# Four-layer GNN: the backward carry of new embeddings moves from stages g and j into h and k, stages b and e are joined to their neighbours, and d's x_dst gets a PSUM bank

## The chip, the cores and the metric

The kernel runs on one core of one Trainium2 chip. The metric is device time in microseconds; the median of three runs stands for a kernel. One further execution is profiled, and all rows below come from that one.

## The reference

There are 100,000 nodes of 64 features and 25,000 edges, sorted by destination (`dst`); the edges are drawn at random, so `src` is scattered. Four message-passing layers follow each other, each with a residual and a layer norm:

```python
x = _layernorm(x + _L0_gnn_ref(x, ..., src, dst))          # cosine gate, sum of src_diff[src] * gate per dst
x = _layernorm(x + _L1_gnn_ref(x, edge_attr_2, ...))       # softmax over each dst, first half of the edges and nodes
x = _layernorm(x + _L2_gnn_ref(x, edge_index, ...))        # attention with 4 heads and self loops
x = _layernorm(x + _L3_gnn_ref(x, edge_index, ...))        # max over each dst of relu([x_i, x_j - x_i] @ W1 + b1) @ W2 + b2
...
# layer 3 (_L2_gnn_ref)
logits = leaky_relu(a_src[src] + a_dst[dst], 0.2)
alpha = softmax of logits over each dst
out = segment_sum(x[src] * alpha[:, :, None], dst).mean(axis=1) + bias
# layer 4 (_L3_gnn_ref)
h = relu(concatenate([x_i, x_j - x_i]) @ W1 + b1)
out = segment_max(h @ W2 + b2, dst)      # 0 where a node has no edge
```

## The kernel before

The edges are cut into 25 **tiles** of 1024 (`NS = 25`, `SE = 1024`); a tile holds two halves of 64 features on 128 partitions and 512 columns. Because the edges are sorted, sums and maxima per destination are scans along the columns, with masks `SAME` and `MORE` at the borders of runs. One row per edge is kept in a DRAM table per layer (`table[0]` to `table[3]`); the row that ends a run holds the node's state. A source state is read with an indirect gather by POOL (128 rows each, eight per tile, four in tile 0: 196 in a stage). The destination's state needs no gather: the last edge of the run has it, and a backward scan over `MORE` carries it to the other edges of the run, into the resident tile set `XD`; source states lie in `XS`. Both are feature-major, so rows from DRAM are transposed by PE into a PSUM bank first.

The program is a sequence of stages, each a block with a barrier at its end:

- **su** setup, and the first gathers (`EARLY` tiles); **a** gathers both ends of all edges, sums per node, fills `table[0]`; **b** the scale of layer 1; **c** layer 1's gates, messages and embeddings.
- **d** layer 2, first half: the backward scan over `XD`, source gathers, z of both ends and their moments, logits; **e** moments to one shift; **f** softmax of one row; **g** layer 2's messages and embeddings.
- **h** layer 3, first half: backward scan, gathers, logits of four heads; **i** softmax; **j** messages of four heads and embeddings.
- **k** layer 4: 25 backward scans (L1809), gathers into `XS` (L1788), then per tile the **stream** (two matmuls, the maximum scan L1826, the norm), and indirect scatters of the embeddings into the output (L1794).

In g and j the tile's new embedding, just stored to a table, is also transposed (`back_pe`, L524) and masked (`back_dve`, L613) into `XD`, so that the scans of h and k find it there. In g the residual is added by PE: `norm_pe_sum` accumulates the centred sum `F` and the centred `XD` into one bank (L567, L568). In j `keep @ XD` (L1752) makes the own state with the self loop for the residual, and `XS - XD` (`diff`, L1715) is scaled by four weights that ACT copies from PSUM into two kept buffers (`KEPT`).

98 **node tiles** of 1024 nodes, each a load, transposes, norm, square, scale and store, pass over the nodes that no edge touches. They have no dependence on the edges and ride in the slots of c (13), d (37) and h (48). `paced` lays them out: a slot holds the stages of node tiles of different age; every second slot also holds a stage of the edge tile ("own"), so an edge tile has two slots. `does` and `lent` choose which slots hold a node tile. Within a slot each engine's instructions are merged by the numbers that the stages `yield`. Two tiles alternate in buffers, indexed by `par`; `P0` to `P7` are the PSUM banks, `W[par][i]` work tiles.

## Time and profile before

| | us |
|---|---|
| runs (three) | 2334.34, 2335.55, 2336.32 |
| median | 2335.55 |
| profiled execution | 2332.22 |
| span within it | 2330.4 |

The stages end, by the last barrier of each in the trace, at (length in brackets): su 54.0; a 535.4 (481.4); b 538.3 (2.9); c 814.5 (276.1); d 1089.9 (275.4); e 1099.4 (9.5); f 1123.8 (24.4); g 1277.1 (153.3); h 1543.1 (266.0); i 1596.4 (53.4); j 1813.0 (216.6); k 2330.4 (517.4). The mean granted clock of TensorE is 0.805. A stage's length says what the whole of it costs; what binds inside it is read from its engines' busy time and from what each waits for.

### The profile page before, as it was taken

Reading aid. Unit: us, or ns where it says so; the run is one execution under the profiler, and the core shown is the slowest. Engines: PE = TensorE matmul, PEld = TensorE weight load, DVE = VectorE, ACT = ScalarE, POOL = GpSimd, SP = SyncE. Lnnn points to the kernel's source line nnn. Section 1 sums busy time; section 2 is a strip of 40 time slices with the busy share of each in tenths; the row PEclk is TensorE's granted clock in tenths of the full one; section 3 lists DMA queues with packets and bytes.
Section 4 is the critical chain, followed back from the end, with each engine's and each line's share of the span. In section 5 each row is a group of like instructions: output and inputs, shape, how many; then the busy total and the mean of one; then the engine's idle time right before and its main releaser. Section 6 shows DMA issues by size and latency. Waiting matters only on the chain. (4 is left out here: it accounts for less than half of the span.)

```text
span 2330.4 us, 24465 instructions
## 1 busy us (share of the span) xinstructions
PE 1356.8 (58%) x6038; PEld 818.4 (35%) x6038; DVE 1486.2 (64%) x3234; ACT 760.7 (33%) x1600; POOL 1343.7 (58%) x1384
## 2 busy tenths in 40 slices
PE   0566644545776588885587777725998255555000
PEld 0344433333443344442344545512444132332000
DVE  2677766665777667776676788866888755555000
ACT  0232322223666456663121555521333011111000
POOL 6777777755777477772000777720000677777776
PEclk9866666667889899998798999967999577776555
DMA  5543433322222233331011444410001111100000
GB/s 128 197 130 107 126 109 95 100 83 74 79 80 73 67 98 105 99 105 51 28 48 57 125 130 136 132 54 22 35 34 38 26 26 26 26 20 19 22 21 20
DMA packets 117601, 171.99 MB, mean 74 GB/s; under 512 B 36000, under 2 KB 42484, under 8 KB 117268
## 3 DMA queue, kind: packets, MB, share of 16 engines
q1 hardware_dynamic: 68804, 120.38, 15.3%
q0 software_dynamic: 43904, 43.81, 9.2%
q10 hardware_dynamic: 4816, 6.88, 0.8%
q8 instruction: 35, 0.57, 0.1%
q14 instruction: 42, 0.34, 0.0%
HBM read 85.39 MB, written 86.79 MB: 74 GB/s over the span
## 5 line engine op out<-in xcount | busy, mean ns | idle before, releaser
L518 POOL DMA_INDIRECT GA<-table,look_i x588 | 579.0, 985 | 414.9 <-PEq L1635 181.0
L1788 POOL DMA_INDIRECT XS<-table,look_i x196 | 193.4, 987 | 342.7 <-SPq L1783 283.2
L1794 POOL DMA_INDIRECT out_x<-XS,seg_i x196 | 193.0, 985 | 62.4 <-issue 62.4
L292 POOL DMA_INDIRECT XD<-in_x,dst_i x196 | 187.4, 956 | 68.2 <-issue 59.5
L292 POOL DMA_INDIRECT XS<-in_x,src_i x196 | 187.7, 958 | 62.6 <-issue 59.5
L591 ACT ACTIVATE work<-P 128x512 f32<-128x512 f32 x100 | 59.6, 596 | 415.8 <-PE P L557 326.6
L557 PE MATMUL P<-center,work 128*128 128x128 f32 x600 | 110.3, 341 | 130.9 <-DVE work L1844 123.5
L541 DVE TENSOR_TENSOR_SCAN work<-SAME,work,P 128x512 f32<-128x512 f32 (+1 forms) x72 | 92.0, 1278 | 107.2 <-PE P L963 104.3
L557 PEld LDWEIGHTS P<-center,work 128*128 128x128 f32 x600 | 94.9, 241 | 160.9 <-issue 137.8
L524 PE MATMUL P<-ident,XS 128*128 128x128 f32 x200 | 54.1, 426 | 124.1 <-DMA XD<-in_x,dst_i 77.0
L715 PE MATMUL P<-center,work 128*128 128x128 f32 x680 | 97.6, 287 | 46.5 <-ACT work L721 32.7
L599 DVE TENSOR_REDUCE small<-work 128x8 f32<-128x512 f32 x100 | 68.0, 680 | 88.9 <-ACT work L591 88.9
L715 PEld LDWEIGHTS P<-center,work 128*128 128x128 f32 x680 | 84.9, 194 | 100.6 <-issue 59.9
L982 PE MATMUL P<-step_up,work 128*128 128x201 bf16 x400 | 66.9, 336 | 74.6 <-DVE GB L1070 59.6
L1760 PE MATMUL P<-work,wh 128*128 128x512 f32 x200 | 100.3, 626 | 2.9 <-DVE work L1721 0.8
L524 PE MATMUL P<-ident,work 128*128 128x128 f32 x400 | 70.2, 303 | 53.1 <-DVE work L606 53.0
L715 PE MATMUL P<-chain,work 128*128 128x128 f32 x680 | 91.5, 278 | 0.0
L755 DVE TENSOR_REDUCE small<-work 128x8 f32<-128x512 f32 x85 | 57.8, 681 | 47.8 <-ACT work L736 47.8
L524 PEld LDWEIGHTS P<-ident,XS 128*128 128x128 f32 x200 | 39.5, 223 | 131.8 <-DMA XD<-in_x,dst_i 80.8
L524 PEld LDWEIGHTS P<-ident,work 128*128 128x128 f32 x400 | 51.0, 155 | 96.4 <-DVE work L606 83.1
L715 PEld LDWEIGHTS P<-chain,work 128*128 128x128 f32 x680 | 84.5, 195 | 0.0
L1070 DVE SCALAR_TENSOR_TENSOR GB<-P,src_f,unit_row 128x200 bf16<-128x200 f32 x200 | 84.1, 421 | 0.0
(377 smaller groups left out, 3535.0 us busy)
## 6 DMA issues: line engine op xcount, KB each, us to landing
table<-work SPq DMA_DIRECT2D x175, 256.0 KB, 2.4
XN<-in_x SPq DMA_DIRECT2D x98, 256.0 KB, 2.7
out_x<-work SPq DMA_DIRECT2D x85, 256.0 KB, 2.3
GA<-table,look_i POOLq DMA_INDIRECT x588
XN<-in_src_pad SPq DMA_DIRECT2D x13, 512.0 KB, 4.9
...
```

Source lines behind the costliest of these rows:

```text
L292: pool.indirect_dma_start(buf[:, s * HW + j * D:s * HW + (j + 1) * D], None, a["x"], bass.IndirectOffsetOnAxis(ap=look[:, s * 8 + j:s * 8 ...
L518: pool.indirect_dma_start(GA[:, par, j * D:(j + 1) * D], None, table_k, bass.IndirectOffsetOnAxis(ap=look[:, s * 8 + j:s * 8 + j + 1], axis=0)
L524: ins = pe.transpose(dst[:, q * 128:(q + 1) * 128], src[:, q * 128:(q + 1) * 128], ident[:, :])
L541: ins = dve.tensor_tensor_scan(F, m, V, start, A.mult, A.add)
L557: ins = pe.matmul(norm_bank(par, far)[:, q * 128:(q + 1) * 128], W[par][4][:, q * 128:(q + 1) * 128], center[:, :], start=True, stop=True)
L599: dve.tensor_reduce(small[:, par, 0:8], rows(W[par][5]), AX, A.add).then_inc(T("variance"), 1)
L715: ins = pe.matmul(p[:, q * 128:(q + 1) * 128], VT[:, q * 128:(q + 1) * 128], w[:, :], start=True, stop=True)
L982: ins = pe.matmul(block_of(par, q), steps(par)[:, h * HW + q * 128:h * HW + (q + 1) * 128], step_up[:, part, 0:RC + 1], start=(part == 0), ...
L1070: ins = dve.scalar_tensor_tensor(spare.bitcast(BF16)[:, q * RC:(q + 1) * RC], block_of(par, q)[:, 0:RC], of_src[:, col], unit_row[:, :], t ...
L1760: pe.matmul(P[4 * par][:, :], wh[g][:, :], W[par][g], start=(g == 0), stop=(g == HEADS - 1)).then_inc(T("head_sum"), 1)
L1788: pool.indirect_dma_start(XS[:, s * HW + j * D:s * HW + (j + 1) * D], None, table[3], bass.IndirectOffsetOnAxis(ap=look_i[:, s * 8 + j:s * ...
L1794: pool.indirect_dma_start(out, bass.IndirectOffsetOnAxis(ap=seg_i[:, s * 8 + j:s * 8 + j + 1], axis=0), XS[:, s * HW + j * D:s * HW + (j + ...
```

## The change

The embeddings of g and j are no longer turned there. h and k read the rows of the table back from DRAM, tile by tile from the last to the first, PE transposes them into a bank, DVE masks that bank in place (L1859 in k) and scans it into `XD` (L1863 in k). h gathers straight into `XS`, walking down with it, subtracts (`differ`), takes 16 logit rows in place of 24, and leaves the own state (`keep @ XD`) in `XD` for j. g adds the residual on DVE (L1615). j drops `diff`, the own matmul and the turn, and has four kept buffers. h has 24 node tiles and d 25; the other 36 move to k (`LEFT`), where the streams and the scatters begin only when all are stored. x_dst's product in d has banks P6 and P7 (`dst_bank`) in place of a shared one. Stage b's work now opens c and e's opens f; the run reductions move from f to the end of a. `EARLY` is 6.

```diff
+ALL = (0, 1, 2, 3)
+LEFT = (1, 2, 3)
...
-            if n >= 0 and stage is not None and not (lent and n % 4 == 1):
+            if n >= 0 and stage is not None and n % 4 in does:
                 at_n, turn = (n, 0) if i is None else (4 * i + n, 2 * i)
                 turn = turn + (n // 2 + 1)
-                if lent and n % 4 == 3:
+                if sparse(does, n % 2):
...
-        EARLY = 5
+        EARLY = 6
...
-                                     .to_broadcast([64, CHAIN])).then_inc(S("mask_tiles"), 16)
-                sp.wait_ge(S("mask_tiles"), 64)
+                                     .to_broadcast([64, CHAIN])).then_inc(SA("mask_tiles"), 16)
...
+        def first_of(n, base, does=ALL):
+            if does == LEFT and n % 4 == 2:
+                return (n + 1) * SE
...
+                    if is_tile(s, 0):
+                        dve.wait_ge(SA("mask_tiles"), 64)
...
+                pe.wait_ge(S0("scale_sums"), 1)
+                pe.matmul(P[0][:, 0:2], ones[:, :], red[:, 0:2], start=True, stop=True).then_inc(S0("scale_all"), 1)
+                pe.wait_ge(S0("scale"), 2)
...
+        dst_bank = lambda par: P[6 + par]
+        z_bank = lambda side, par: (own_bank, dst_bank)[side](par)
...
                 def dst_z(T, s, par, k):
-                    yield 3
-                    pe.wait_ge(S1(f"cube0{par}"), k)
+                    yield 1
+                    if not (isinstance(k, int) and k == 1):
+                        pe.wait_ge(S1(f"row{par}"), k - 1)
                     pe.wait_ge(S1(f"back{par}"), k)
-                    pe.matmul(own_bank(par)[:, :], wfc[:, :], at(XD, (NS - 1) - s), start=True, stop=True).then_inc(S1(f"z1{par}"), 1)
+                    pe.matmul(dst_bank(par)[:, :], wfc[:, :], at(XD, (NS - 1) - s), start=True, stop=True).then_inc(S1(f"z1{par}"), 1)
...
-                nodes_tensor(pe, S1, 0, (2, states), (3, src_z), (4, dst_z), (5, logits), unrolled=True, lent=True)
+                nodes_tensor(pe, S1, 0, (2, states), (2, dst_z), (3, src_z), (3, logits), unrolled=True, does=(0, 2))
...
-                pipelined(pe, S3, None, message, None, partial(norm_pe_sum, pe), partial(back_pe, pe), unrolled=True)
+                pipelined(pe, S3, None, message, None, partial(norm_pe, pe), unrolled=True)
...
-                pipelined(dve, S3, None, message, summed, partial(norm_dve, dve), partial(back_dve, dve, step=3))
+                    dve.wait_ge(T("summed"), k)
+                    dve.tensor_tensor(W[par][4], W[par][7], at(XD, s), A.add).then_inc(T("u"), 1)
+                pipelined(dve, S3, None, message, summed, partial(norm_dve, dve))
 
...
-                gather_rounds(pool, S4, look_i, table[2])
+                for s in range(NS):
+                    r = (NS - 1) - s
+                    for j in filled(r):
+                        pool.indirect_dma_start(XS[:, r * HW + j * D:r * HW + (j + 1) * D], None, table[2],
+                                                bass.IndirectOffsetOnAxis(ap=look_i[:, r * 8 + j:r * 8 + j + 1], axis=0)
+                                                ).then_inc(S4(f"gathered_tile{r}"), 16)
...
+                def differ(T, s, par, k):
+                    yield 1
+                    r = (NS - 1) - s
+                    dve.wait_ge(S4(f"fm{par}"), k)
+                    dve.wait_ge(S4(f"back{par}"), k)
+                    dve.tensor_tensor(at(XS, r), P[4 * par + 1][:, :], at(XD, r), A.subtract).then_inc(S4(f"differ{par}"), 1)
+                
+                def back(T, s, par, k):
+                    yield 0
+                    r = (NS - 1) - s
+                    dve.wait_ge(S4(f"turned{par}"), k)
+                    dve.scalar_tensor_tensor(back_bank(par), at(MORE, r), 0.0, back_bank(par), A.is_equal, A.mult).then_inc(S4(f"kept{par}"), 1)
+                    dve.wait_ge(S4(f"kept{par}"), k)
+                    start = car[:, :]
+                    if s:
+                        older, turn = tile_before(par, k)
+                        dve.wait_ge(S4(f"back{older}"), turn)
+                        start = XD[:, (r + 1) * HW:(r + 1) * HW + 1]
+                    dve.tensor_tensor_scan(at(XD, r)[:, ::-1], at(MORE, r)[:, ::-1], back_bank(par)[:, ::-1], start, A.mult, A.add).then_inc(S4(f"back{par}"), 1)
+                nodes_vector(dve, S4, NODES, (2, back), (3, differ), unrolled=True, does=(0, 2))
...
+                def turn(T, s, par, k):
+                    yield 0
+                    pe.wait_ge(S4(f"row{par}"), 16 * k)
+                    if k > 1:
+                        pe.wait_ge(S4(f"back{par}"), k - 1)
+                    transpose4(pe, back_bank(par), GA[:, par, :]).then_inc(S4(f"turned{par}"), 1)
...
+                    pe.matmul(P[4 * par + 1][0:16, :], two_l[:, 0:16], at(XS, r), start=True, stop=False)
+                    pe.matmul(P[4 * par + 1][0:16, :], two_l[:, 16:32], at(XD, r), start=False, stop=True).then_inc(S4(f"parts{par}"), 1)
+
+                def own(T, s, par, k):
+                    yield 1
+                    r = (NS - 1) - s
+                    pe.wait_ge(S4(f"read{par}"), k)
+                    pe.matmul(P[4 * par + 1][:, :], keep[:, :], at(XD, r), start=True, stop=True).then_inc(S4(f"own{par}"), 1)
+                nodes_tensor(pe, S4, NODES, (1, turn), (2, states), (3, logits), (4, own), unrolled=True, does=(0, 2))
...
+                    act.wait_ge(S4(f"own{par}"), k)
+                    if not is_tile(s, NS - 1):
+                        act.wait_ge(S4(f"back{1 - par}"), k + par)
+                    act.activation(at(XD, (NS - 1) - s), P[4 * par + 1][:, :], ACT.Copy).then_inc(S4(f"kept_own{par}"), 1)
...
-        WB = lambda par, g: P[4 * par + (3, 2, 3, 2)[g]][:, :]
-        KEPT = lambda par, g: (XN, GB)[g % 2][:, par, :]
+        WB = lambda par, g: P[4 * par + (3, 1, 3, 1)[g]][:, :]
+        spare = src_wide[:, :].bitcast(F32).rearrange("p (a c) -> p a c", a=2)
+        KEPT = lambda par, g: (XN[:, par, :], GB[:, par, :], W[par][8], spare[:, par, :])[g]
...
-                        dve.tensor_tensor(W[par][g], DIFF, KEPT(par, g), A.mult).then_inc(T("scaled"), 1)
+                        dve.tensor_tensor(W[par][g], at(XS, s), KEPT(par, g), A.mult).then_inc(T("scaled"), 1)
...
-                    dve.wait_ge(T("own"), k)
+                    yield 7
                     dve.wait_ge(T("summed"), k)
-                    dve.scalar_tensor_tensor(W[par][4], P[4 * par + 1][:, :], bias2, F, A.add, A.add).then_inc(T("u"), 1)
-                keeping(dve, S5)
-                pipelined(dve, S5, None, message, summed, partial(norm_dve, dve, far=True), partial(back_dve, dve))
+                    dve.scalar_tensor_tensor(W[par][4], at(XD, s), bias2, F, A.add, A.add).then_inc(T("u"), 1)
+                pipelined(dve, S5, None, message, summed, partial(norm_dve, dve, steps=(3, 5)))
...
-                    pe.matmul(P[4 * par + 1][:, :], keep[:, :], at(XD, s), start=True, stop=True).then_inc(T("own"), 1)
...
-                pipelined(pe, S5, None, message, None, partial(norm_pe, pe, far=True), partial(back_pe, pe))
+                pipelined(pe, S5, None, message, None, partial(norm_pe, pe, step=2))
...
-                        if g >= 2:
-                            act.wait_ge(T("scaled"), base + g - 1)
-                        elif not (isinstance(k, int) and k < 2):
-                            act.wait_ge(T("scaled"), base - 2 + g + 1)
+                        if not (isinstance(k, int) and k < 2):
+                            act.wait_ge(T("scaled"), base - HEADS + g + 1)
...
+                    sp.dma_start(GA[:, par, :], rows_of(table[3], ((NS - 1) - s) * SE)).then_inc(S6(f"row{par}"), 16)
+                nodes_sync(sp, S6, NODES, (0, load), does=LEFT, unrolled=True)
+                sp.sem_inc(S6("nodes_stored"), 1)
...
+                pool.wait_ge(S6("nodes_stored"), 1)
...
-                for s in range(NS):
+
+                def back(T, s, par, k):
+                    yield 0
                     r = (NS - 1) - s
-                    x = at(XD, r)[:, ::-1]
+                    dve.wait_ge(S6(f"turned{par}"), k)
+                    dve.scalar_tensor_tensor(turn_bank(par), at(MORE, r), 0.0, turn_bank(par), A.is_equal, A.mult).then_inc(S6(f"kept{par}"), 1)
+                    dve.wait_ge(S6(f"kept{par}"), k)
                     if s:
                         dve.wait_ge(S6("back"), s)
-                    dve.tensor_tensor_scan(x, at(MORE, r)[:, ::-1], x, XD[:, (r + 1) * HW:(r + 1) * HW + 1] if s else car[:, :],
-                                           A.mult, A.add).then_inc(S6("back"), 1)
+                    dve.tensor_tensor_scan(at(XD, r)[:, ::-1], at(MORE, r)[:, ::-1], turn_bank(par)[:, ::-1],
+                                           XD[:, (r + 1) * HW:(r + 1) * HW + 1] if s else car[:, :], A.mult, A.add).then_inc(S6("back"), 1)
+                nodes_vector(dve, S6, NODES, (2, back), unrolled=True, does=LEFT)
+                dve.wait_ge(S6("nodes_stored"), 1)
+                dve.sem_inc(S6("streams"), 2)
...
+                def turn(T, s, par, k):
+                    yield 0
+                    pe.wait_ge(S6(f"row{par}"), 16 * k)
+                    if s > 1:
+                        pe.wait_ge(S6("back"), s - 1)
+                    transpose4(pe, turn_bank(par), GA[:, par, :]).then_inc(S6(f"turned{par}"), 1)
+                nodes_tensor(pe, S6, NODES, (1, turn), unrolled=True, does=LEFT)
+                pe.wait_ge(S6("streams"), 2)
```

On PE in g the steady loop stood so, for one tile and the start of the next (`XS` with `wfc` is the tile's product, `GA` with `spread` its weights, `eprj` its edge part, `center` the norm, `ident` the turn):

```order
L524 MATMUL P3<-ident,work 128x128 x4
L567 MATMUL P6<-center,work 128x128
L568 MATMUL P6<-center,XD 128x128
L567 MATMUL P6<-center,work 128x128
L568 MATMUL P6<-center,XD 128x128
L567 MATMUL P6<-center,work 128x128
L568 MATMUL P6<-center,XD 128x128
L567 MATMUL P6<-center,work 128x128
L568 MATMUL P6<-center,XD 128x128
L1580 MATMUL P4<-XS,wfc 128x512
L1583 MATMUL P5<-GA,spread 128x512
```

Now two tiles read:

```order
L1586 MATMUL P4<-XS,wfc 128x512
L1589 MATMUL P5<-GA,spread 128x512
L1590 MATMUL P4<-work,eprj 128x512
L565 MATMUL P2<-center,work 128x128 x4
L1586 MATMUL P0<-XS,wfc 128x512
L1589 MATMUL P1<-GA,spread 128x512
L1590 MATMUL P0<-work,eprj 128x512
```

The four transposes and the four matmuls with `XD` are gone; the norm is one group of four.

On DVE in g (`L541` and `L549` are the sum's scan, `L599` and `L607` the norm's reduce, `L606` and `L614` the embedding) two tiles stood before as

```order
L541 SCALAR_TENSOR_TENSOR work<-SAME,work 128x512
L599 TENSOR_REDUCE small<-work 128x8
L613 SCALAR_TENSOR_TENSOR XD<-MORE,P3 128x512
L602 RECIPROCAL small<-small 128x8
L606 TENSOR_TENSOR work<-P6,small 128x512
L1601 TENSOR_TENSOR work<-P4,work 128x512
L541 SCALAR_TENSOR_TENSOR work<-SAME,work 128x512
L599 TENSOR_REDUCE small<-work 128x8
L613 SCALAR_TENSOR_TENSOR XD<-MORE,P7 128x512
L602 RECIPROCAL small<-small 128x8
L606 TENSOR_TENSOR work<-P2,small 128x512
L1601 TENSOR_TENSOR work<-P0,work 128x512
```

and stand now as

```order
L1615 TENSOR_TENSOR work<-work,XD 128x512
L607 TENSOR_REDUCE small<-work 128x8
L610 RECIPROCAL small<-small 128x8
L614 TENSOR_TENSOR work<-P6,small 128x512
L1607 TENSOR_TENSOR work<-P4,work 128x512
L549 SCALAR_TENSOR_TENSOR work<-SAME,work 128x512
L1615 TENSOR_TENSOR work<-work,XD 128x512
L607 TENSOR_REDUCE small<-work 128x8
L610 RECIPROCAL small<-small 128x8
L614 TENSOR_TENSOR work<-P2,small 128x512
L1607 TENSOR_TENSOR work<-P0,work 128x512
L549 SCALAR_TENSOR_TENSOR work<-SAME,work 128x512
```

The mask into `XD` (L613) is gone and the addition of `XD` (L1615) has come behind the scan.

On PE in j (`wh0` to `wh3` are the heads) one tile stood before as

```order
L524 MATMUL P3<-ident,work 128x128 x4
L557 MATMUL P2<-center,work 128x128 x4
L1746 MATMUL P7<-GA,spread 128x512
L1746 MATMUL P6<-GA,spread 128x512
L1752 MATMUL P5<-XD,keep 128x512
L1746 MATMUL P7<-GA,spread 128x512
L1746 MATMUL P6<-GA,spread 128x512
L1760 MATMUL P4<-work,wh0 128x512
L1760 MATMUL P4<-work,wh1 128x512
L1760 MATMUL P4<-work,wh2 128x512
L1760 MATMUL P4<-work,wh3 128x512
```

and stands now as

```order
L1787 MATMUL P7<-GA,spread 128x512
L1787 MATMUL P5<-GA,spread 128x512
L1787 MATMUL P7<-GA,spread 128x512
L1787 MATMUL P5<-GA,spread 128x512
L565 MATMUL P6<-center,work 128x128 x4
L1800 MATMUL P4<-work,wh0 128x512
L1800 MATMUL P4<-work,wh1 128x512
L1800 MATMUL P4<-work,wh2 128x512
L1800 MATMUL P4<-work,wh3 128x512
```

The four weight matmuls go together in two banks (P7, P5), ahead of the norm and the heads; transposes and own states are gone.

On DVE at the start of k (`car` and `top` are the carry's starts, L1816 begins the stream of tile 0) there stood before

```order
L643 MEMSET car 128x1
L1802 MEMSET top 128x1
L1809 SCALAR_TENSOR_TENSOR XD<-MORE,car,XD 128x512
L1809 SCALAR_TENSOR_TENSOR XD<-MORE,XD 128x512 x24
L1816 TENSOR_SCALAR work<-SAME 128x512
L1817 MEMSET work 128x512
L1826 SCALAR_TENSOR_TENSOR work<-work,top,P0 128x512
```

and after it stands, from the second turn on, with node tiles (L686 to L769, banks P6, P3) between,

```order
L1859 SCALAR_TENSOR_TENSOR P5<-MORE,P5 128x512
L1863 SCALAR_TENSOR_TENSOR XD<-MORE,XD,P5 128x512
L753 RECIPROCAL small<-small 128x8
L755 TENSOR_TENSOR P6<-P6,small 128x512
L757 TENSOR_TENSOR P6<-P6,bias_row 128x512
L686 TENSOR_REDUCE small<-work 128x8
L763 TENSOR_REDUCE small<-work 128x8
L753 RECIPROCAL small<-small 128x8
L755 TENSOR_TENSOR P3<-P3,small 128x512
L757 TENSOR_TENSOR P3<-P3,bias_row 128x512
L766 RECIPROCAL small<-small 128x8
L769 TENSOR_TENSOR work<-P6,small 128x512
```

The backward scans read a masked PSUM bank and alternate with node tiles; all 25 of them and the 36 node tiles stand ahead of the first stream.

## Rows read from the trace of the kernel before

**Rows 1.** Windows: length, then busy us (instructions) of PE, PEld, DVE, ACT, POOL; clock:

```profile
535.40:538.30 2.90, 0.59 (x2) 0.50 (x2) 0.74 (x5) 0.17 (x1) 0.00 (x0) 0.50 0.00 0
814.50:1089.90 275.40, 228.96 (x1092) 124.34 (x1092) 199.88 (x388) 160.58 (x411) 194.10 (x196) 0.97 0.34 96
1123.80:1277.10 153.30, 121.34 (x625) 73.86 (x625) 103.03 (x156) 36.18 (x76) 0.00 (x0) 0.95 0.13 46
1277.10:1543.10 266.00, 186.77 (x1160) 129.29 (x1160) 202.04 (x362) 132.70 (x290) 193.17 (x196) 0.96 0.43 124
1596.40:1813.00 216.60, 195.68 (x650) 87.21 (x650) 179.11 (x279) 75.35 (x151) 0.00 (x0) 0.95 0.09 33
1813.00:2330.40 517.40, 167.80 (x450) 97.01 (x450) 202.50 (x305) 52.23 (x100) 386.39 (x392) 0.64 0.10 23
```

**Rows 2.** Instructions of POOL's two lines in k, gathers and scatters:

```profile
L1788 POOL DMA_INDIRECT XS<-table,look_i x196: 954/958/1667, 1813.7 to 2065.4; - x196
...
L1794 POOL DMA_INDIRECT out_x<-XS,seg_i x196: 974/978/1202, 2066.9 to 2321.0; - x196
```

**Rows 3.** Instructions of the maximum scan of k:

```profile
L1826 DVE TENSOR_TENSOR_SCAN work<-work,P x24: 1278/1280/1281, 1863.3 to 2148.5; 128x512 f32<-128x512 f32 x24
```

**Rows 4.** Timeline of DVE at the last tile of k:

```profile
2156.67 0.69 DVE L599 TENSOR_REDUCE small<-work 128x8 f32<-128x512 f32 x1 [2.86 <-ACT work L591]
2157.72 0.20 DVE L602 RECIPROCAL small<-small 128x8 f32<-128x8 f32 x1 [0.37 <-ACT small L594]
```

**Rows 5.** Timeline of DVE in g, about one tile:

```profile
1195.03 0.20 DVE L602 RECIPROCAL small<-small 128x8 f32<-128x8 f32 x1
...
1195.97 0.68 DVE L1601 TENSOR_TENSOR work<-P,work 128x512 f32<-128x512 f32 x1
1197.28 1.28 DVE L541 TENSOR_TENSOR_SCAN work<-SAME,work 128x512 f32<-128x512 f32 x1 [0.63 <-DVE work L1601]
1199.22 0.69 DVE L599 TENSOR_REDUCE small<-work 128x8 f32<-128x512 f32 x1 [0.65 <-ACT work L591]
1199.83 0.68 DVE L613 SCALAR_TENSOR_TENSOR XD<-MORE,P 128x512 f32 x1
1200.59 0.20 DVE L602 RECIPROCAL small<-small 128x8 f32<-128x8 f32 x1
```

**Rows 6.** Waits of DVE in g (1135 to 1270): total us, times, longest:

```profile
DVE work L541 <- DVE work L1601: 9.5, 23, 0.7
```

**Rows 7.** Timeline of PE in j, one tile:

```profile
1690.44 4.07 PE L1760 MATMUL P<-work,wh 128*128 128x512 f32 x8
1694.35 0.60 PE L524 MATMUL P<-ident,work 128*128 128x128 f32 x4
1695.19 1.16 PE L557 MATMUL P<-center,work 128*128 128x128 f32 x8 [0.24 <-DVE work L1730]
...
1696.81 1.12 PE L1752 MATMUL P<-XD,keep 128*128 x2
...
1698.40 1.12 PE L1760 MATMUL P<-work,wh 128*128 128x512 f32 x2
```

**Rows 8.** Timeline of DVE in j, from the scan to u:

```profile
1693.00 1.27 DVE L541 TENSOR_TENSOR_SCAN work<-SAME,work,P 128x512 f32<-128x512 f32 x1
1694.38 0.75 DVE L1730 SCALAR_TENSOR_TENSOR work<-P,vec,work 128x512 f32<-128x512 f32 x1
```

**Rows 9.** Timeline of POOL, a's first gather:

```profile
54.81 0.94 POOL L292 DMA_INDIRECT XD<-in_x,dst_i  x1 [8.72 <-POOLq L185]
```

**Rows 10.** Timeline at the end of d, SyncE's last logit store:

```profile
1086.66 0.86 SPq L1464 DMA_DIRECT2D logit_d<-work  x2
```

**Rows 11.** Timeline of DVE around the border of e and f:

```profile
1098.23 0.16 DVE L1530 COPY vec<-P 128x1 f32<-128x1 f32 x1 [0.74 <-PE P L1550]
...
1104.11 0.42 DVE L886 SCALAR_TENSOR_TENSOR work<-work,vec 128x200 f32<-128x200 f32 x1
```

**Rows 12.** Waits in h, 1290 to 1520 us:

```profile
DVE small L755 <- ACT work L736: 38.5, 45, 1.8
```

366 lines of the change are left out of this document (179 added, 187 removed).

## The prediction

> **What bounds the kernel now.** I read the time by stages first, since its engines are never all busy at once. The windows of the six stages [rows 1] show two kinds. In d and h POOL's column is 194.10 and 193.17 us for 196 gathers, and a gather costs more than its busy time: the 196 of k begin between 1813.7 and 2065.4 [rows 2], which is 251.7 / 195 = 1.29 us each. 196 x 1.29 = 253 us of d's 275.4 and of h's 266.0: there POOL is the bound, and what DVE, ACT and PE do beside it costs nothing until one of them needs more than the eight gathers of a tile, 10.3 us. In g and j POOL does nothing: these are rings among PE, ACT and DVE, and any operation on the ring costs time. k is both. Its gathers end at 2066, its scatters follow at once, and the last begins at 2321.0 [rows 2], so POOL alone fills 508 of the 517.4 us. Beside that runs a serial chain of maximum scans: L1826 begins at 1863.3 for the second tile and at 2148.5 for the last [rows 3], 285.2 / 23 = 12.40 us per tile, and the last embedding comes 0.9 us after the reciprocal at 2157.72 [rows 4]. POOL's last scatter starts 163 us later, so today that chain has much room.
>
> In g the timeline of DVE [rows 5] repeats after 5.56 us (1195.03 to 1200.59). The ring runs embedding, transposes, norm, square, reduce; DVE stands idle 0.65 us for the square and 0.63 us for its own product before the scan, in the mean 9.5 / 23 = 0.41 us [rows 6]. In j PE sets the beat [rows 7]: 1690.44 to 1698.40 is 7.96 us per tile, with heads to 1694.35, transposes (L524), norm (L557), weights and own states (L1752), and almost no gap. DVE there follows closely [rows 8].
>
> **Setup, a, b and c.** One more tile is gathered in setup. POOL sat idle 8.72 us before its first gather of a [rows 9]; moving eight gathers into that idle shortens a, which ends on its gathers, by nearly all of it: -7.5, with 0 and -8.7 as bounds. Setup also sheds its wait for the masks, which DVE now makes at its first edge. The four run reductions move behind a's last store, beside work that ends later. The short stage b lasts 2.90 us [rows 1] and now runs beside c's first gathers: -2.9 (bounds 0 and -2.9; c's gathers bind it, so a late start of DVE is caught up).
>
> **d.** x_dst's product gets its own bank, 12 node tiles leave, and the last stages of a tile follow two slots sooner. Beside the gathers this is worth nothing, since POOL binds. After them it is: the last gather ends near 1068, the last logit store is issued at 1086.66 [rows 10], 18 us of tail. Bounds are 0 and -18, as a tail can't vanish; one slot's worth, half of it, is my value: -8.5.
>
> **e and f joined.** The shift is ready at 1098.23 and first used at 1104.11 [rows 11]; between lie a barrier, reductions that now ran earlier and loads that can run beside e. Left is a hand-over of 0.3: -5.6 (bounds 0 and -5.9).
>
> **g.** The four XD matmuls, the four transposes and the mask (L613, 0.68 us) go; DVE gains u = F + XD. That breaks the ring: an embedding releases nothing but a store. DVE should bind: reciprocal to v 0.94 [rows 5], v to scan 0.68 + 0.41 = 1.09 [rows 5, 6], scan to u 1.38 as in j [rows 8], the reduce 0.69, reduce to reciprocal 1.05 [rows 4]: 5.15 us. 24 x (5.56 - 5.15) = 9.8, and the last tile sheds transposes and mask, 0.6 + 0.7 and hand-overs: -11.5. Bounds: 24 x (5.56 - 4.9) + 2 = 18 if all DVE gaps close, 4 if v to scan stays 1.31 and hand-overs grow.
>
> **h.** PE now turns (four transposes), DVE masks and scans, differ subtracts, and own states (keep @ XD) are made here; SP adds 25 loads. 24 node tiles leave. DVE's 202.04 us [rows 1] hold 48 node tiles and 25 scans of 1.28, so a node tile costs (202.04 - 32) / 48 = 3.54 us; DVE loses 85 and gains 25 x (0.68 + 0.68) = 34. POOL still binds and its gathers, freed of slots, cannot go faster than 1.29 us: -1 for two fewer logit stores in the tail, bounds -4 and +5 (own comes one slot after the logits). **i** loses one addition of 128x800, by size 0.68 x 800 / 512 = 1.1 us, and a load: -1.
>
> **j.** PE loses transposes (1694.35 to 1695.19, 0.84 us) and own states (about 1.06 of 1.12) [rows 7]: 7.96 - 1.90 = 6.06 us. DVE loses diff and mask: 179.11 / 25 = 7.16 [rows 1], less 2 x 0.68 is 5.8. Two engines so close, with ACT between them through four kept buffers, will not reach the larger of the two; I take 6.5: 23 x 1.46 = -33. Bounds -43 (6.06) and -15 (7.3).
>
> **k.** The back scans get a turn and a mask, 36 node tiles come in, and the streams wait until all nodes are stored. This is the one place that must lose cover. DVE's node phase: 36 x 3.54 = 127, and 25 x (0.68 + 1.28) = 49, together 176. DVE waits in h for ACT's square 38.5 / 45 = 0.86 us per node tile [rows 12]; here DVE has more to do between, and I take 0.5: 18. With 10 for the first load and the last store the phase is X = 204 to 206. Then comes an unchanged stretch: 6 to the first scan (an estimate from the few operations ahead of it), 24 x 12.40 + 9 to the last embedding, eight scatters (7 x 1.29) and the 9.4 from the last scatter's start at 2321.0 [rows 2] to k's end: 331 in all. So k = max(517, X + 331) = 537: +20. Were X 186 or less, k would not change; at 0.86 per wait and 20 of hand-overs X is 227 and the loss 41. Bounds 0 and +60.
>
> The scan in k and h now reads PSUM. The rows show no price for that: a scan from SBUF takes 1.28 us in g [rows 5], one from PSUM 1.27 in j [rows 8]. The Trainium skill, "VectorE: DVE Perf Modes", section on the TRN2 errata, gives a PSUM source 62 cycles more than an SBUF source, by its clock an estimated 65 ns, or 1.6 us for k's 25; the rows disagree and decide.
>
> **The sum.** -7.5 - 2.9 - 8.5 - 5.6 - 11.5 - 1 - 1 - 33 + 20 = -51. The profiled execution took 2332.2 us: 2281.2. The median of the runs is 2335.55, 3.3 above it: **2284.5**.
>
> **Rivals.** *A, slower.* The node phase in k runs at h's slot pace instead of DVE's sum: h's 266.0 us are about 50 slots, 5.15 each after its tail, so X = 267 and k = 598, +81. Then the sum is -51 + 61 = +10, 2345. For it: each slot is a chain through SP, PE, ACT and DVE, and half the slots of a pair now have a turn. Against: h's pace is POOL's. It decides from X about 262 on. Chance 0.08. *B.* j stays on its ring: PE still waits for the kept copies, at 7.4 to 7.5 us a tile; gain 11 to 13 instead of 33, 2305. For it: weights now come in one burst of four through two banks, and each pair waits for ACT. Against: four buffers let ACT run ahead. 0.14. *C.* The phase in k fits below the gathers' shadow (X under 186), 2264.5. For it: the busy sum is 176; against: 0.86 of wait per node. 0.10. *D.* TensorE's clock falls in g. Its granted clock was 0.95 there with PE busy 121.34 of 153.30 us, and 0.64 in k with 167.80 of 517.40 [rows 1]; after the change PE has 4.85 - 1.1 - 0.6 = 3.1 us of work in a tile of 5.15. At the lower level (1.2 GHz) that is 6.2, which binds: 24 x 0.66 = +16 in place of -11.5, 2312. Against: a fall at 60% is shown nowhere here, and DVE leaves PE no long idle. 0.05. Beside it stands the Trainium skill, "TensorE: Matmul & The Clock Gate", section on HAM oscillation: a PE with repeated idle gaps is throttled, which would make the time D's; k's row agrees, g's at 0.95 does not show it. *E.* The joined stages give nothing, since what stood in their gaps is still waited for: +17 on the sum, 2301. 0.05.
>
> **The numbers.** My own case has the remaining 0.58, with its own range 2265 to 2303 (j's, g's and k's bounds seldom fall on one side together). The range 2255 to 2320 leaves out A and far ends of k and of j. Within 0.2%, about what a measurement here can tell from no change, means 2331 to 2340. A gives most of the slower chance, 0.07, and 0.03 lies within: faster 0.90.
>
> **What would show it.** In the trace after: setup's POOL idle before a near 1 us; no stage b or e; d's last logit store some 10 us after its last gather; DVE in g almost without idle and 5.1 to 5.2 us from reciprocal to reciprocal; POOL in h still 1.29 us per gather without longer gaps; j's heads 6.5 us apart, with PE waiting a little for DVE's products; in k the first maximum scan near 211 us after its start, and POOL idle between gathers and scatters, then between the scatters of two tiles, as it waits for embeddings 12.4 us apart. Wrong would make it above all X in k, where each 0.5 us per node tile is 18 us, and j's beat, where each 0.5 us is 12.

## The result and the profile after

The changed kernel takes 2275.34 us (median of four runs, 2270.75 to 2276.04), the kernel before 2335.94 beside it: a ratio of 0.9733 (95% interval 0.9713 to 0.9753), 60.6 us faster. The profiled execution has a span of 2269.0 us, 61.4 less than before. By stages, from barrier to barrier:

| stage | before | after | moved | forecast |
|---|---|---|---|---|
| su and a | 535.4 | 530.9 | -4.5 | -7.5 |
| b and c | 279.0 | 272.3 | -6.7 | -2.9 |
| d | 275.4 | 263.8 | -11.6 | -8.5 |
| e and f | 33.9 | 28.1 | -5.8 | -5.6 |
| g | 153.3 | 139.5 | -13.8 | -11.5 |
| h | 266.0 | 258.6 | -7.4 | -1 |
| i | 53.3 | 51.4 | -1.9 | -1 |
| j | 216.6 | 180.0 | -36.6 | -33 |
| k | 517.4 | 544.4 | +27.0 | +20 |

The windows of d, g, h, j and k after the change, which answer to [rows 1] (length, then busy us and instructions of PE, PEld, DVE, ACT and POOL, then TensorE's granted clock):

```profile
803.20:1067.00 263.80, 209.34 (x852) 95.99 (x852) 160.65 (x304) 135.64 (x351) 188.93 (x196) 0.94 0.29 76
1095.10:1234.60 139.50, 91.45 (x325) 43.34 (x325) 103.41 (x156) 38.53 (x76) 0.00 (x0) 0.90 0.14 50
1234.60:1493.20 258.60, 172.94 (x830) 99.88 (x830) 153.86 (x244) 80.97 (x170) 187.15 (x196) 0.92 0.36 103
1544.60:1724.60 180.00, 149.90 (x500) 67.31 (x500) 146.20 (x229) 77.95 (x151) 0.00 (x0) 0.95 0.11 40
1724.60:2269.00 544.40, 297.54 (x1270) 217.44 (x1270) 346.46 (x582) 134.91 (x280) 386.11 (x392) 0.76 0.23 69
```

Two columns are worth a second look. POOL's 196 gathers of h took 193.17 us before and take 187.15 now, though their number and size are as they were (they only go straight into `XS`, from the last tile down). And in g DVE's busy time is as it was (103.41, before 103.03) in a stage 14 us shorter, while PE lost a quarter of its work: the stage changed from a ring into DVE's queue, which an experiment below tests.

DVE's timeline in g, which answers to [rows 5]:

```profile
1161.43 0.20 DVE L610 RECIPROCAL small<-small 128x8 f32<-128x8 f32 x1 [0.37 <-ACT small L602]
1161.76 0.69 DVE L614 TENSOR_TENSOR work<-P,small 128x512 f32<-128x512 f32 x1
1162.36 0.68 DVE L1607 TENSOR_TENSOR work<-P,work 128x512 f32<-128x512 f32 x1
1163.67 1.28 DVE L549 TENSOR_TENSOR_SCAN work<-SAME,work 128x512 f32<-128x512 f32 x1 [0.62 <-DVE work L1607]
1165.09 0.69 DVE L1615 TENSOR_TENSOR work<-work,XD 128x512 f32<-128x512 f32 x1
1165.70 0.68 DVE L607 TENSOR_REDUCE small<-work 128x8 f32<-128x512 f32 x1
1166.75 0.20 DVE L610 RECIPROCAL small<-small 128x8 f32<-128x8 f32 x1 [0.37 <-ACT small L602]
```

5.32 us from reciprocal to reciprocal here and 4.97 for the next tile, as the wait ahead of the scan alternates: in the mean of a pair 5.15. No wait for ACT's square is left.

PE's timeline in j, which answers to [rows 7]:

```profile
1642.07 3.60 PE L1800 MATMUL P<-work,wh 128*128 128x512 f32 x8
1645.61 0.60 PE L1787 MATMUL P<-GA,spread 24*128 24x512 bf16 x2
1646.76 0.87 PE L1787 MATMUL P<-GA,spread 24*128 24x512 bf16 x2 [0.55 <-ACT XN L1815]
1647.56 1.16 PE L565 MATMUL P<-center,work 128*128 128x128 f32 x8
1648.56 1.02 PE L1800 MATMUL P<-work,wh 128*128 128x512 f32 x2
```

The heads begin 6.49 us apart, 7.96 before. PE waits 0.55 us per tile for ACT's first kept copy; the rest, 5.94, is its own work.

In k, the maximum scan and POOL's two lines, which answer to [rows 2, 3]:

```profile
L1883 DVE TENSOR_TENSOR_SCAN work<-work,P x24: 1279/1280/1281, 1959.3 to 2239.7; 128x512 f32<-128x512 f32 x24
L1883 DVE TENSOR_TENSOR_SCAN work<-work,top,P x1: 1281/1281/1281, 1946.4 to 1946.4; 128x512 f32<-128x512 f32 x1
...
L1837 POOL DMA_INDIRECT XS<-table,look_i x196: 951/955/1231, 1725.3 to 1971.3; - x196
...
L1844 POOL DMA_INDIRECT out_x<-XS,seg_i x196: 973/977/1297, 1972.6 to 2259.6; - x196
```

The first maximum scan comes 221.8 us after k's start, not 211 as forecast; the chain then runs at 280.4 / 23 = 12.19 us per tile. Scatters start right behind the gathers, without the pause that the forecast named as a sign, but they now take 287 us, before 254: POOL waits 33.9 us in 22 waits for embeddings. The end of k is the chain's, no longer POOL's.

### The profile page after: what moved, and what is told of

It is laid out like the page before. It is cut to its first block and busy times, and to the rows that moved or that the text cites. A ratio compares the mean times of both kernels' runs of the same rounds, so it can differ in the third digit from the quotient of the medians.

```text
span 2269.0 us, 23442 instructions
## 1 busy us (share of the span) xinstructions
PE 1385.2 (61%) x5838; PEld 834.3 (37%) x5838; DVE 1508.9 (67%) x3257; ACT 771.3 (34%) x1600; POOL 1329.7 (59%) x1384
## 5 line engine op out<-in xcount | busy, mean ns | idle before, releaser
L526 POOL DMA_INDIRECT GA<-table,look_i x392 | 378.7, 966 | 169.0 <-issue 118.9
L1837 POOL DMA_INDIRECT XS<-table,look_i x196 | 187.6, 957 | 302.8 <-POOLq L194 243.4
L1636 POOL DMA_INDIRECT XS<-table,look_i x196 | 187.1, 955 | 220.9 <-POOLq L194 161.4
L565 PE MATMUL P<-center,work 128*128 128x128 f32 x800 | 142.1, 332 | 167.7 <-DVE work L1901 122.4
L565 PEld LDWEIGHTS P<-center,work 128*128 128x128 f32 x800 | 121.9, 233 | 216.8 <-issue 142.2
L723 PE MATMUL P<-center,work 128*128 128x128 f32 x680 | 110.6, 312 | 102.3 <-ACT work L729 95.3
L532 PE MATMUL P<-ident,XS 128*128 128x128 f32 x300 | 72.5, 388 | 146.3 <-DMA XD<-in_x,dst_i 50.0
L549 DVE TENSOR_TENSOR_SCAN work<-SAME,work,P 128x512 f32<-128x512 f32 (+1 forms) x72 | 91.9, 1277 | 96.4 <-PE P L961 93.5
L723 PEld LDWEIGHTS P<-center,work 128*128 128x128 f32 x680 | 93.7, 213 | 156.0 <-ACT work L729 127.4
L599 ACT ACTIVATE work<-P 128x512 f32<-128x512 f32 x100 | 59.5, 595 | 237.1 <-PE P L565 237.1
L686 DVE TENSOR_REDUCE small<-work 128x8 f32<-128x512 f32 x110 | 75.1, 683 | 71.0 <-ACT work L734 71.0
L532 PEld LDWEIGHTS P<-ident,XS 128*128 128x128 f32 x300 | 51.4, 200 | 173.4 <-DMA XS<-table,look_i 57.0
L532 PE MATMUL P<-ident,GA 128*128 128x128 f32 x400 | 73.8, 316 | 59.6 <-DMA GA<-table,look_i 41.5
L607 DVE TENSOR_REDUCE small<-work 128x8 f32<-128x512 f32 x100 | 67.8, 678 | 58.1 <-ACT work L599 57.7
L723 PE MATMUL P<-chain,work 128*128 128x128 f32 x680 | 101.8, 299 | 0.0
L665 ACT ACTIVATE small<-small,vec 128x8 f32<-128x8 f32 x195 | 58.1, 298 | 108.1 <-DVE small L763 79.4
```

What stands on the lines that cost most here:

```text
L526: pool.indirect_dma_start(GA[:, par, j * D:(j + 1) * D], None, table_k, bass.IndirectOffsetOnAxis(ap=look[:, s * 8 + j:s * 8 + j + 1], axis=0)
L532: ins = pe.transpose(dst[:, q * 128:(q + 1) * 128], src[:, q * 128:(q + 1) * 128], ident[:, :])
L549: ins = dve.tensor_tensor_scan(F, m, V, start, A.mult, A.add)
L565: ins = pe.matmul(norm_bank(par, far)[:, q * 128:(q + 1) * 128], W[par][4][:, q * 128:(q + 1) * 128], center[:, :], start=True, stop=True)
L607: dve.tensor_reduce(small[:, par, 0:8], rows(W[par][5]), AX, A.add).then_inc(T("variance"), 1)
L686: dve.tensor_reduce(sm(par, 0), rows(W[par][1]), AX, A.add).then_inc(T("ss1"), 1)
```

## The experiments

In each, stage lengths of the profiled execution are compared with those of the changed kernel; where a stage isn't touched they differ by up to 4 us in c, 3 in d, about 2 in a and in k and 1 elsewhere, which bounds what such a length can tell. X, the node phase of k, is followed by the time of the first maximum scan after k's start, which the forecast put 6 us behind X; where k isn't touched that time lies between 221.6 and 224.4 us. Times are given with the kernel before on the same chip.

### What sets the node phase of k: fewer node tiles

```diff
-LEFT = (1, 2, 3)
+LEFT = (2, 3)
...
-        back_bank = lambda par: P[6 + par][:, :]
+        back_bank = lambda par: P[7][:, :]
...
-                nodes_vector(dve, S4, NODES, (2, back), (3, differ), unrolled=True, does=(0, 2))
+                nodes_vector(dve, S4, NODES, (2, back), (3, differ), unrolled=True, does=(0, 1, 2))
```

> The changed kernel with 12 of k's 36 node tiles moved to h (36 in h, 24 in k); for this h's turn uses one PSUM bank (P7) in place of two. Theory 1: k lasts as long as its node phase X plus an unchanged stretch of 328 us, or as POOL's gathers and scatters alone need (about 512), whichever is longer. X falls from 216 by 12 x (3.54 + 0.77) = 52 to about 164, 164 + 328 = 492, so POOL alone decides: k 544 to 512-517, minus 27 to 32. h gets 42 us of DVE work beside 246 us of gathers with 154 us of DVE work now, and stays bound by POOL: plus 0 to 3. Median about 2248. Theory 2: k's streams and scatters hinder each other on POOL, so k stays above 535. Theory 3: h's slots, not POOL, bind with 36 node tiles or with one bank: h grows by 15 or more and eats half of the gain.

2295.46 us, before 2331.13: ratio 0.9845 (0.9820 to 0.9871), slower than the changed kernel's 0.9733. k fell by 3.0 to 541.4 only and h grew by 27 to 285.6. The first maximum scan of k came 218.6 us after its start, so a third of the node tiles less left the phase as it was. The window over k's node phase, DVE's longest wait there, and PE's norm at one of its waits (h36_k24_one_bank):

```profile
1757.00:1957.00 200.00, 116.07 (x576) 108.17 (x574) 129.83 (x211) 54.66 (x118) 151.66 (x159) 0.64 0.39 114
...
DVE small L686 <- ACT work L734: 56.9, 24, 4.0
...
1841.78 2.08 PE L723 MATMUL P<-center,work 128*128 128x128 f32 x8 [6.48 <-ACT work L729]
```

and the same in the changed kernel, where the norm is seen at both levels:

```profile
1730.00:1932.00 202.00, 131.00 (x812) 119.69 (x812) 169.89 (x291) 81.03 (x177) 152.93 (x162) 0.80 0.49 144
...
DVE small L686 <- ACT work L734: 18.9, 24, 3.9
DVE small L763 <- ACT work L744: 4.6, 12, 0.4
DVE small L766 <- ACT small L665: 4.0, 11, 0.4
DVE work L769 <- DVE small L766: 0.3, 1, 0.3
...
1832.54 2.08 PE L723 MATMUL P<-center,work 128*128 128x128 f32 x8 [2.17 <-ACT work L729]
1834.41 1.91 PE L723 MATMUL P<-chain,work 128*128 128x128 f32 x8
...
1838.68 1.16 PE L723 MATMUL P<-center,work 128*128 128x128 f32 x8 [0.78 <-ACT work L729]
1839.68 1.06 PE L723 MATMUL P<-chain,work 128*128 128x128 f32 x8
```

DVE lost 40 us of work and gained 38 us of one wait. So X isn't DVE's sum: what the engines wait for from slot to slot fills whatever the work leaves. Theory 1 as written fell. Theory 2's sign came, k above 535, but not for its reason: from the first maximum scan to k's end it takes 322.8 us, as in the changed kernel (322.6), so it is X that stayed long. Theory 3 held for h. Whether the bank or the node tiles cost h its 27 us was told apart by another run:

```diff
-        back_bank = lambda par: P[6 + par][:, :]
+        back_bank = lambda par: P[7][:, :]
...
-                    if k > 1:
-                        pe.wait_ge(S4(f"back{par}"), k - 1)
+                    if s:
+                        pe.wait_ge(S4(f"back{1 - par}"), k - 1 + par)
```

> The changed kernel with one PSUM bank for h's turn in place of two, node tiles as in the changed kernel (24 in h). h took 258.7 us there and 285.6 with 36 node tiles and one bank. Theory 1 (the bank): the turn must wait for the scan before it; h 275 or more. Theory 2 (the node tiles and their chain through the slots): h stays within 3 us of 258.7, and the 27 us are the price of 12 more node tiles.

h 258.4 us (2271.26 in its one run, before 2332.73): the bank costs nothing, the 12 node tiles cost h 27 us, 2.3 each, although POOL's last gather begins 246.4 us after h's start in both. That there too it is the chain through the slots is likely (DVE waits 49.2 us for ACT's square in that h) but wasn't tried.

### What sets it: the order on DVE

```diff
                 def back(T, s, par, k):
-                    yield 0
+                    yield 2.5
```

(the `back` of k)

> The changed kernel with the mask and the backward scan of k placed behind the node tiles' second reduce and scaling in each slot on DVE, in place of ahead of them. In the changed kernel DVE waited 27.8 us in the node phase, 18.9 of it for ACT's square behind PE's norm, and X was 216 us, not 205. Theory A (order): ACT's short root waits for the reduce that stands behind the 2 us of mask and scan, and all that ACT does for the next node tile queues behind it; with the new order DVE's waits fall below 18 us and X by 8 to 12. Theory B (clock): PE falls to its lower level in its gaps, 2.08 against 1.16 us for a norm, and that sets the wait; the order does not matter, X changes by less than 3.

2261.57 us, before 2331.13: 0.9705 (0.9685 to 0.9724). k 531.3, minus 13.1. The first scan and DVE's waits for ACT's square roots (L665) and its square (L734) (k_back_late):

```profile
L1883 DVE TENSOR_TENSOR_SCAN work<-work,top,P x1: 1280/1280/1280, 1936.0 to 1936.0; 128x512 f32<-128x512 f32 x1
...
DVE small L753 <- ACT small L665: 5.7, 11, 1.3
DVE small L766 <- ACT small L665: 4.0, 11, 0.4
DVE small L686 <- ACT work L734: 3.9, 1, 3.9
```

The first scan comes 207.7 us after k's start, 14 sooner; the wait for the square fell from 18.9 to 3.9 us and DVE's waits together from 27.8 to 14.3. X fell by more than the 8 to 12 of theory A, and theory B's under 3 fell: the order on DVE counts. The way that theory A gave for it is not shown. ACT's waits for the two reduces ahead of its roots did not shrink (49.9 us in the changed kernel, 65.5 now); what shrank is its wait for PE's norm, 50.4 to 23.4. The granted clock of the phase rose too, from 0.80 to 0.84, so a part may be the clock's.

### What sets it: PE's order, and the clock

```diff
-                nodes_tensor(pe, S6, NODES, (1, turn), unrolled=True, does=LEFT)
+                nodes_tensor(pe, S6, NODES, (1, turn), unrolled=True, does=LEFT, at_=-1)
```

(`at_` is the number that `node_pe0` yields, 1 elsewhere.)

> The changed kernel with the next node tile's transposes ahead of this one's norm on PE in k's slots, in place of behind it; DVE's order as in the changed kernel. In h36_k24_one_bank 12 node tiles fewer left a pair of slots in k at 8.2 us (8.45 before) with DVE busy 127 of 199 us, so not DVE's work but a chain through the slots set X. Theory 1 (chain over PE: norm, transposes, ACT's copy, next norm): PE waited 63.7 us for that copy; now it lies beside the norm, X falls by 15 or more, k 544 to 530 or less. Theory 2 (chain over ACT's roots, which wait for DVE's reduces, as the late scan showed): the copy still queues behind the roots, X changes by less than 5.

2271.07 us, before 2333.36: 0.9730 (0.9708 to 0.9752), the changed kernel's ratio. The first scan at 217.7 after the start, 4.1 sooner, k 539.6: theory 2 within its bound of 5, and little more than such numbers differ by anyway. Next the kernel of the first experiment with both orders changed, and with filler for PE:

> h36_k24_one_bank with k's scan late and k's transposes first; read for k alone. There k took 541 us with the first maximum scan 218 us after its start, DVE busy 127 of 199 us and PE's mean granted clock 0.63. Theory 1 (the order sets the chain): the roots no longer wait behind the scan, the first scan comes 180 us after the start or earlier, and k falls to 512-517, where POOL alone decides. Theory 2 (PE's clock sets it: norms of 2.08 + 1.91 us where 36 node tiles had mostly 1.16 + 1.06): PE stays as idle, the clock low, and the first scan comes later than 200 us.

```diff
                     transpose4(pe, turn_bank(par), GA[:, par, :]).then_inc(S6(f"turned{par}"), 1)
+                    if par:
+                        yield 5
+                        for q in range(14):
+                            pe.matmul(P[2][:, q % 4 * 128:q % 4 * 128 + 128], ident[:, :], ident[:, :], start=True, stop=True)
```

> h36_k24_one_bank with 14 matmuls of ident on ident into bank P2 that nothing reads, in every second turn of k, where PE waits 6.5 us for ACT's copy; read for k alone. Theory 2 (clock): the granted clock in the node phase rises from 0.63 to over 0.8, norms take 1.16 + 1.06 us, and the first maximum scan comes 15 to 40 us earlier than the 218 us after k's start, k 525 or less, although PE does more. Theory 1 (order): the chain stands for DVE's and ACT's queues, and more work on PE leaves X as it is within 5 us or lengthens it.

One run each, 2289.01 and 2282.78 us, before 2332.73. The node phase of the one with both orders (h36_k24_late):

```profile
1760.00:1945.00 185.00, 106.47 (x564) 98.04 (x565) 127.16 (x205) 52.69 (x114) 140.20 (x148) 0.74 0.42 122
...
L1883 DVE TENSOR_TENSOR_SCAN work<-work,top,P x1: 1281/1281/1281, 1962.8 to 1962.8; 128x512 f32<-128x512 f32 x1
```

and of the one with filler (h36_k24_filler):

```profile
1758.00:1940.00 182.00, 137.93 (x912) 129.05 (x912) 128.44 (x207) 54.24 (x116) 138.00 (x145) 0.81 0.43 124
...
L1883 DVE TENSOR_TENSOR_SCAN work<-work,top,P x1: 1278/1278/1278, 1957.0 to 1957.0; 128x512 f32<-128x512 f32 x1
```

The filler's first scan comes 203.4 us after k's start, 15.2 sooner than without it, at a mean granted clock of 0.81 in place of 0.64, although PE does more: useless matmuls made k 14.1 us shorter. This is the lower edge of theory 2's 15 to 40, and k's 527.3 misses its 525; theory 1 (within 5 us, or longer) fell. The two orders together gave 10.5 (208.1), far from theory 1's 180, and the clock rose with them, to 0.74. So both hold a part. Each node tile has two groups of norm matmuls on PE. They ran at 1.06 to 1.16 us in 48 of 72 in the changed kernel, in 2 of 48 with 24 node tiles, and with the filler in 22 of 48, where PE's norms took 75.0 us together in place of 93.4. When node tiles leave, PE stands idle longer and falls to its lower level (the norm of 2.08 us behind a wait of 6.48), and the chain gets back a part in slow norms of what it lost in work. Neither brings X under 186; what the other 200 us of that chain consist of in order was not taken further and stays open.

One number held through these edits: k's end less its first maximum scan is 322.6, 323.6, 321.9, 322.8, 324.4, 324.0 and 321.8 us (changed kernel, k_back_late, k_load_first, the three with 24 node tiles, and the last run below), and 320.5 to 323.5 in the six other runs. The phase behind the gate is fixed within some 2 us, and each us of X counts whole.

### Why h gained 7 us: the scan's operands

```diff
-                    dve.scalar_tensor_tensor(back_bank(par), at(MORE, r), 0.0, back_bank(par), A.is_equal, A.mult).then_inc(S4(f"kept{par}"), 1)
+                    dve.scalar_tensor_tensor(W[par][8], at(MORE, r), 0.0, back_bank(par), A.is_equal, A.mult).then_inc(S4(f"kept{par}"), 1)
...
-                    dve.tensor_tensor_scan(at(XD, r)[:, ::-1], at(MORE, r)[:, ::-1], back_bank(par)[:, ::-1], start, A.mult, A.add).then_inc(S4(f"back{par}"), 1)
+                    dve.tensor_tensor_scan(at(XD, r)[:, ::-1], at(MORE, r)[:, ::-1], W[par][8][:, ::-1], start, A.mult, A.add).then_inc(S4(f"back{par}"), 1)
```

> The changed kernel with h's mask written to an SBUF tile, so that the backward scan reads two SBUF operands and not PSUM. In the kernel before 24 of h's 196 gathers lasted over 1.0 us, each beside a backward scan from SBUF, and gathers began every 1.291 us; in the changed kernel 1 did, every 1.260. Theory P: a scan with all its operands in SBUF holds up a gather's issue on POOL by about 0.25 us; then some 20 to 25 gathers are long again, the period is 1.285 to 1.295, and h lasts 5 to 7 us longer. Theory Q: the fewer node tiles in h made the gathers faster; then the period stays 1.26 and h the same within 1 us.

2279.34 us, before 2331.13: 0.9781 (0.9761 to 0.9801). h 268.0, plus 9.3. POOL's gathers of h (min, median and max ns), and one beside a scan (h_scan_sbuf):

```profile
L1636 POOL DMA_INDIRECT XS<-table,look_i x196: 951/955/1900, 1238.0 to 1492.8; - x196
...
1346.92 1.28 DVE L1662 TENSOR_TENSOR_SCAN XD<-MORE,XD,work 128x512 f32<-128x512 uint8 x1
...
1347.07 1.90 POOL L1636 DMA_INDIRECT XS<-table,look_i  x1 [0.30 <-issue]
```

against the changed kernel's

```profile
L1636 POOL DMA_INDIRECT XS<-table,look_i x196: 951/955/1016, 1235.3 to 1481.0; - x196
```

The gather that begins 0.15 us after the scan takes 1.90 us and not 0.95. Of 196 gathers 18 are over 1.0 us, 17 of them beside a scan, where the changed kernel has one; the period is 1.307 us, above even the 1.291 of the kernel before. Theory P, with a price above its bound (about 0.5 us per long gather, 9 us in all, 5 to 7 expected). Beside the same scan from PSUM no gather of h was over 1.0 us.

### What g and j are bound by

```diff
-                pipelined(pe, S3, None, message, None, partial(norm_pe, pe), unrolled=True)
+                pipelined(pe, S3, None, message, None, partial(norm_pe_sum, pe), unrolled=True)
...
-                    dve.wait_ge(T("summed"), k)
-                    dve.tensor_tensor(W[par][4], W[par][7], at(XD, s), A.add).then_inc(T("u"), 1)
```

> The changed kernel with g's residual added on PE again (four more matmuls with XD in the norm) and not on DVE; no turn in g. Theory 1: DVE alone binds g at 5.13 us per tile; without its addition of 0.69 and the hand-over it needs 4.4 to 4.6, PE needs 3.1 + 1.1 = 4.2, and g falls from 139.5 to about 123 to 127. Theory 2: what remains is a ring (sum, norm on PE, square, reduce), and PE's longer norm takes the place of the addition: g within 4 us of 139.5. Theory 3: PE's clock decides; it was 0.90 in g and with more work rises, so g falls further than DVE's sum says.

2255.81 us, before 2331.13: 0.9680 (0.9661 to 0.9699). g 121.9, minus 17.6: theory 1, a little past its 123 to 127. The steady beat fell from 5.15 us to 4.30, by the addition's 0.69 and its hand-over; the clock rose to 0.95 as theory 3 said, but is not needed for it. And the turn put back, the addition staying on DVE:

```diff
-                pipelined(dve, S3, None, message, summed, partial(norm_dve, dve))
+                keeping(dve, S3)
+                pipelined(dve, S3, None, message, summed, partial(norm_dve, dve), partial(back_dve, dve, step=3))
...
-                pipelined(pe, S3, None, message, None, partial(norm_pe, pe), unrolled=True)
+                pipelined(pe, S3, None, message, None, partial(norm_pe, pe), partial(back_pe, pe), unrolled=True)
```

> The changed kernel with g's turn put back (four transposes on PE and the mask into XD on DVE, as before; h overwrites what they leave), the residual's addition staying on DVE. Theory 1 (DVE binds g): the mask alone counts, 0.69 us and little more per tile: 5.13 to 5.8 or 5.9, g 139.5 to 156 to 159, more than the 153.3 of the kernel before, where PE made the addition. Theory 2 (the ring through the embedding bound g before, not DVE's sum): the embedding's way to PE and back costs on top, over 6.2 us per tile and g over 166. Theory 3: the turn lies beside other work; g rises by less than 6 and the gain of g came from the other edit.

2284.53 us, before 2333.36: 0.9788 (0.9763 to 0.9813). g 147.9, plus 8.4. The windows of g in the two, g_sum_pe

```profile
1098.40:1220.30 121.90, 108.85 (x525) 63.36 (x525) 85.79 (x131) 38.65 (x76) 0.00 (x0) 0.95 0.16 57
```

and g_turn:

```profile
1096.20:1244.10 147.90, 102.83 (x425) 53.94 (x425) 116.44 (x181) 38.40 (x76) 0.00 (x0) 0.92 0.13 47
```

With the two kernels they make a square:

| g, us | sum on PE | sum on DVE |
|---|---|---|
| with the turn | 153.3 (before) | 147.9 |
| without the turn | 121.9 | 139.5 (after) |

With the turn, moving the sum to DVE saves 5.4: the wait of 0.65 us for the square behind PE's longer norm [rows 5] is gone in g_turn. Without the turn the same move costs 17.6, because DVE binds. Taking out the turn alone would have given 31.4. In g_turn the mask lies partly in the wait that DVE had for ACT's root (0.37 per tile), so g rose by 8.4, between theory 3's 6 and theory 1's 16.5: none of the three gave its size. In g_sum_pe PE, busy 108.85 of 121.90 us, hardly waits for the sum any more (2.2 us in a stretch of 95, for DVE's scan), so it is next to bind.

```diff
                     for g in range(2, HEADS):
-                        yield 1
+                        yield 2
...
-                pipelined(pe, S5, None, message, None, partial(norm_pe, pe, step=2))
+                pipelined(pe, S5, None, message, None, partial(norm_pe, pe, step=1))
```

> The changed kernel with j's norm put between the two pairs of weight matmuls on PE, in place of behind both. In the changed kernel PE waits 0.55 us per tile for ACT's first kept copy before the second pair, and the heads begin 6.48 us apart. Theory 1 (PE's queue binds j): the norm lies in that wait, 5.9 to 6.0 per tile, j 180.0 to 166-169. Theory 2 (DVE with 5.85 us of work per tile, or ACT, binds): the heads then wait for the products; j falls by less than 4.

2288.24 us, before 2333.36: 0.9804 (0.9782 to 0.9825). j 190.7, plus 10.7. Both theories fell. PE's one wait in j over 130 us (j_norm_between):

```profile
PE P L565 <- DVE work L1775: 19.0, 18, 1.1
```

The norm needs u, which DVE makes last in its round; in the changed kernel the second pair of weights ran in that time, now it queues behind the norm's wait, and DVE's products wait in turn. PE's 0.55 us of idle was the smaller of two waits.

### Together

> The changed kernel with three edits of this study together: g's residual on PE, j's norm between the weight pairs, k's scan late. If they touch separate stages their gains add: 17.6 in g and 13.1 in k as measured alone, and 11 to 13 in j by theory 1 there (0 to 4 by theory 2): 2275.3 - 30.7 - 12 = about 2232 by the first, 2242 by the second, on a chip where the kernel before takes 2335.9; a ratio of 0.955 to 0.960 to the kernel before.

2253.44 us, before 2333.36: 0.9650 (0.9621 to 0.9680). g 121.2, j 190.7, k 529.9: the gains add, and j's loss with them, which was not known when this was expected and puts the ratio above the expected 0.955 to 0.960.

> The changed kernel with g's residual on PE, k's scan late and k's next transposes ahead of the norm (without the edit in j, which cost 10.7 there). If the gains add: 17.6 in g, 13.1 in k by the late scan, and up to 4.8 more in k by the transposes, if they lie on another stretch of the chain than the late scan's: 2275.3 - 31 to - 36 = 2239 to 2245, a ratio of 0.958 to 0.961 to the kernel before. If the two edits in k take away the same wait, k stays at 531.

2246.69 us, before 2332.73: 0.9627 (0.9611 to 0.9644), against 0.9733 (0.9713 to 0.9753) for the changed kernel: faster than that, just short of the expected 0.958 to 0.961, and not told apart from the 0.9650 of the three edits. g 121.9, k 535.1. The two orders in k don't add: k_back_late alone has 531.3.

## Why the prediction was right, and where it was not

The forecast was 2284.5 us in 2255 to 2320, the time is 2275.34. By its steps:

- **g, right in mechanism and size of the beat.** 5.15 us per tile was forecast as DVE's own sum, and 5.15 is the steady mean. The square shows that DVE binds there, and what the forecast didn't see: that the addition which it priced inside the 5.15 costs 17.6.
- **j, right in size, partly by luck.** 6.5 was taken between 6.06 and 7.3 without a sum, and 6.49 is measured. PE was expected to wait for DVE's products; it waits 0.55 us for ACT's kept copy, which is the wait that rival B named, at a smaller price than B's 7.4 to 7.5. The gain itself is read from PE's rows, which lost the transposes and the own states; no run put one of them back, so the share of each is not shown.
- **k, right in kind, wrong in its working.** k is X plus a fixed stretch: 331 was summed, counted from 6 us ahead of the first scan, so 325 from the scan, and 322.6 is measured. X came from DVE's busy sum with 0.5 us of wait per node tile; the first scan came at 221.8, 11 late. The step "here DVE has more to do between, and I take 0.5" failed: the waits were 27.8 us, 0.77 per node tile. Worse, the formula's terms don't act as terms: 12 node tiles fewer, at 3.54 + 0.5 each, should have taken off 48 us and took off 3. It is the chain through the slots that rival A named; that it ran at 8.45 us per pair of slots and not at h's 10.3 was not forecast by anything, so that X came near is in part luck.
- **h, wrong by 6.** "Its gathers, freed of slots, cannot go faster than 1.29 us": they begin every 1.26. The 1.29 held gathers that were lengthened beside scans from SBUF. d has the same gain in part (1.296 to 1.269, 5 us of its 11.6; 8 gathers over 1.0 us instead of 23), though its scan still reads SBUF; why fewer of its gathers met a scan wasn't tried. d's tail gave about 6.5 of the 8.5 forecast, and its last logit store came 10 us after the last gather, as said.
- **su and a, over-estimated.** Setup's last early gather now begins at 54.70, and a's first still finds POOL idle:

```profile
54.70 0.94 POOL L301 DMA_INDIRECT XD<-in_x,dst_i  x1 [0.30 <-issue]
61.09 0.94 POOL L301 DMA_INDIRECT XS<-in_x,src_i  x1 [5.44 <-issue]
```

  The idle of 8.72 us [rows 9] shrank to 5.44 and not to 1: the last of those gathers lands at 57.1 us (before: 51.9), setup's barrier comes behind that, and setup ends 6 us later. This takes back more than half of the 10.5 us that a lost.
- **c** gained 3.8 more than b's 2.9. Its gathers' period fell from 1.283 to 1.273, 2 us; the rest is within what c's length varies by.
- **e, f and i** came out within 1 us.

The misses partly cancel: 19 us more gained in c, d, g, h and j than forecast, 10 less in a and k, which is the 10 us between the forecast sum of -51 and the span's -61.4, with 1 from i. Of the rivals, C (X under 186) and E (e and f gave their 5.8) fell. So did D: g's clock was 0.90, but 22 of the 25 norms took 1.05 to 1.16 us and only three, two early and the last, 2.07 or 2.08. A's mechanism was there at a smaller price, and B's wait too.

The scan from PSUM costs DVE nothing, as the rows said (1.28 us in k after). What it does for POOL is stated by the Trainium skill, "SBUF — State Buffer", section "Who interferes with whom": a DVE instruction with two SBUF inputs contends with a GpSimd instruction that reads SBUF, one with at most one SBUF input does not, outside the 2-port modes. This case's runs agree: in h 17 long gathers beside scans with both inputs in SBUF, none with one in PSUM. The forecast had the row of that scan and asked only what it costs DVE.
